# Moving the text gather, U1's mean, the residuals and b2 in a fused embedding, attention and FFN kernel

### Which function is being tuned?

```python
# x: (2, 1, 1024, 256), x_txt: (2, 32) ids, D = 256, 16 heads of 16, m = 64
h = tanh(x @ W1 + b1); energy = h @ W2 + b2
img = (x * softmax(energy, axis=1)).sum(axis=1)     # softmax over an axis of one
h = concat([img, onehot(x_txt) @ w], axis=1)        # 1024 + 32 rows

n = layernorm(h)
q, k, v = n @ Wq.T + bq, n @ Wk.T + bk, n @ Wv.T + bv      # split in 16 heads
phi = lambda z: (exp(z @ orf.T / dk**0.25 - (z*z).sum(-1)/(2*sqrt(dk))) + 1e-6) / sqrt(m)
out = (phi(q) @ (phi(k).T @ v)) / (phi(q) @ phi(k).sum(rows))
h = h + out @ Wo.T + bo

n = layernorm(h)
return h + gelu(n @ U1 @ V1 + b1) @ U2 @ V2 + b2
```

### What does the change do?

The gather of the text rows is issued after the last chunk of rows has landed. U1's sum, mean and subtraction move behind the projections, with the mean in a bank of its own. The third tile of 8 rows is computed with 128 columns or rows in the output projection, the transposes and V2, its padding being zeros or ones that GpSimd sets. One residual product moves ahead of the normalisers, the other two stay behind the numerators. b2 is added by three identity products into the residual's bank, where V2 then adds too, in place of GpSimd's additions. The products of ones of the tail are dropped and some at the start. Ups and downs are interleaved, with four banks for the ups. One of three results is copied by ScalarE.

```diff
         rec = sb("rec", [P, KD, NB, 2])
-        att = sb("att", [P, KD, N2])
+        att = sb("att", [P, KD, TILES2 * P])
         st2 = sb("st2", [P, TILES2, 6])
...
         ve2 = sb("ve2", [P, TILES2])
-        yb = sb("yb", [P, TILES2, D])
         p_raw = sb("p_raw", [P, N2])
...
         act_ff = sb("act_ff", [P, FT, N2])
-        uT = sb("uT", [P, N2])
+        uT = sb("uT", [P, TILES2 * P])
         res = sb("res", [P, TILES2, D])
...
-        KVT_BANK, DEN_BANK, NUM_BANK = [1, 2], [6, 7], [4, 5]
-        R_BANK, X2_BANK, P_BANK, ROOT_BANK = [0, 3, 1], [2, 6, 7], 4, 5
-        F_BANK, U_BANK, Y2_BANK = [0, 3, 1, 2, 6, 7, 4], 5, [3, 1, 2]
-        IDLE2_BANK, IDLE3_BANK = 5, 2
+        KVT_BANK, DEN_BANK, NUM_BANK = [4, 5], [6, 7], [4, 5]
+        R_BANK, X2_BANK, P_BANK, ROOT_BANK = [1, 2, 0], [3, 6, 7], 4, 5
+        F_BANK, U_BANK = [3, 6, 7, 4], 5
+        U1_BANK = 2
...
         wkv_added, wq_added, u1_added = sem("wkv_added"), sem("wq_added"), sem("u1_added")
-        yb_ready, p_copied = sem("yb_ready"), sem("p_copied")
+        p_copied, pool_set = sem("p_copied"), sem("pool_set")
         u1_mean_done, u1_centred = sem("u1_mean_done"), sem("u1_centred")
...
+        def whole_cols(t):
+            return slice(t * P, (t + 1) * P)
...
-            pool.wait_ge(ids_safe, 1)
-            nc.gpsimd.indirect_dma_start(
-                out=xh[:, TXT_TILE, :], out_offset=None, in_=emb,
-                in_offset=bass.IndirectOffsetOnAxis(ap=idu[:, 0:1], axis=0)).then_inc(txt_gathered, 16)
...
             nc.gpsimd.memset(qphi[:, :, N2:N2P], 1.0).then_inc(pads_set, 1)
+            nc.gpsimd.memset(att[:, :, N2:TILES2 * P], 0.0)
+            nc.gpsimd.memset(uT[:, N2:TILES2 * P], 0.0)
+            nc.gpsimd.memset(rs2[:], 1.0).then_inc(pool_set, 1)
+            nc.gpsimd.memset(hb[:, TILES2 - 1, :], 0.0).then_inc(pool_set, 1)
...
+            def gather_txt():
+                pool.wait_ge(ids_safe, 1)
+                pool.wait_ge(x_in[CHUNKS - 1], 16)
+                nc.gpsimd.indirect_dma_start(
+                    out=xh[:, TXT_TILE, :], out_offset=None, in_=emb,
+                    in_offset=bass.IndirectOffsetOnAxis(ap=idu[:, 0:1], axis=0)).then_inc(txt_gathered, 16)
...
                 pool.wait_ge(out_in, 16)
+                pool.wait_ge(pool_set, 2)
                 for t, g in enumerate(OWN_TILES):
...
             rstd(1)
+            gather_txt()
             rstd(2)
...
                 nc.gpsimd.tensor_tensor(rs2[0:r, t:t + 1], ve2[0:r, t:t + 1], mhalf[0:r, 0:1], ALU.pow).then_inc(rstd2_ready, 1)
-            pool.wait_ge(rest_in, 16)
-            for t in range(TILES2):
-                r = ROWS2[t]
-                pool.wait_ge(y_copied, t + 1)
-                nc.gpsimd.tensor_tensor(yb[0:r, t, :], y2[0:r, t, :], b2r[0:r, :], ALU.add).then_inc(yb_ready, 1)
...
                 act.wait_ge(wo_done, t + 1)
-                r = ROWS2[t]
-                nc.scalar.activation(y2[0:r, t, :], ps[0:r, R_BANK[t], 0:D], ACT.Copy).then_inc(y_copied, 1)
+                nc.scalar.activation(y2[:, t, :], ps[:, R_BANK[t], 0:D], ACT.Copy).then_inc(y_copied, 1)
...
                 r = ROWS2[t]
-                nc.scalar.activation(y2T[:, :, own_cols(t)], halves(ps[:, X2_BANK[t], 0:KD * r]), ACT.Copy).then_inc(y2T_ready, 1)
+                nc.scalar.activation(y2T[:, :, own_cols(t)], halves(ps[:, X2_BANK[t], 0:KD * P])[:, :, 0:r], ACT.Copy).then_inc(y2T_ready, 1)
...
                                      bias=b1f[:, FORDER[i]:FORDER[i] + 1]).then_inc(gelu_ready, 1)
+            act.wait_ge(y_done, 2)
+            nc.scalar.activation(res[:, 1, :], ps[:, R_BANK[1], 0:D], ACT.Copy).then_inc(fin_ready[1], 1)
...
                 dve.wait_ge(mean_done, 2)
+                for k in range(KD):
+                    nc.vector.tensor_tensor(wq[:, k, :], wq_raw[:, k, :], ps[:, rotation_bank(("mean", 1)), 0:D], ALU.subtract).then_inc(centred, 1)
+            def centre_u1():
                 dve.wait_ge(u1_mean_done, 1)
                 for k in range(KD):
-                    nc.vector.tensor_tensor(wq[:, k, :], wq_raw[:, k, :], ps[:, rotation_bank(("mean", 1)), 0:D], ALU.subtract).then_inc(centred, 1)
-            def centre_u1():
-                dve.wait_ge(rest_in, 16)
-                for k in range(KD):
-                    nc.vector.tensor_tensor(u1c[:, k, :], u1[:, k, :], ps[:, rotation_bank(("mean", 1)), D:D + P], ALU.subtract).then_inc(u1_centred, 1)
+                    nc.vector.tensor_tensor(u1c[:, k, :], u1[:, k, :], ps[:, U1_BANK, D:D + P], ALU.subtract).then_inc(u1_centred, 1)
...
             project(("kv", 5))
-            add_halves(u1_sum, u1, rest_in, u1_added)
             centre_queries()
-            centre_u1()
             project(("txt", 8))
...
             project(("kv", 7))
+            add_halves(u1_sum, u1, rest_in, u1_added)
             query_eps(0)
+            centre_u1()
...
                 dve.wait_ge(num_done, hh + 1)
-                nc.vector.tensor_tensor(att[:, hh, :], ps[:, NUM_BANK[hh], 0:N2], rden[:, hh, 0:N2], ALU.mult).then_inc(att_ready, 1)
+                nc.vector.tensor_tensor(att[:, hh, 0:N2], ps[:, NUM_BANK[hh], 0:N2], rden[:, hh, 0:N2], ALU.mult).then_inc(att_ready, 1)
...
             dve.wait_ge(u_done, 1)
+            dve.wait_ge(pool_set, 2)
             nc.vector.tensor_copy(uT[:, 0:P], ps[:, U_BANK, 0:P]).then_inc(u_ready, 1)
...
-            for t in range(TILES2):
+            for t in (0, 2):
                 r = ROWS2[t]
-                dve.wait_ge(yb_ready, t + 1)
                 dve.wait_ge(y_done, t + 1)
-                nc.vector.tensor_tensor(res[0:r, t, :], ps[0:r, Y2_BANK[t], 0:D], yb[0:r, t, :], ALU.add).then_inc(fin_ready[t], 1)
+                nc.vector.tensor_copy(res[0:r, t, :], ps[0:r, R_BANK[t], 0:D]).then_inc(fin_ready[t], 1)
...
                     pe.wait_ge(centred, 2 * KD)
-                    pe.wait_ge(u1_centred, KD)
                 else:
...
             def u1_mean():
-                mean_of(u1_sum, u1_added, ps[:, rotation_bank(("mean", 1)), D:D + P]).then_inc(u1_mean_done, 1)
+                mean_of(u1_sum, u1_added, ps[:, U1_BANK, D:D + P]).then_inc(u1_mean_done, 1)
...
             pe.wait_ge(ones_set, 1)
-            keep_busy(12 * P)
+            keep_busy(8 * P)
             spread_bias()
-            keep_busy(2 * P)
+            keep_busy(P)
             hidden(0)
...
             query_mean()
-            u1_mean()
             turn(5)
...
             sums(8)
+            def residual(t):
+                pe.wait_ge(hb_ready, t + 1)
+                nc.tensor.matmul(ps[:, R_BANK[t], 0:D], idn[:], hb[:, t, :], start=True, stop=False, skip_group_check=True)
...
             key_sums(ksum, P, True, False)
+            u1_mean()
             score(7)
...
-            def residual(t):
-                r = ROWS2[t]
-                nc.tensor.matmul(ps[0:r, R_BANK[t], 0:D], idn[0:r, 0:r], hb[0:r, t, :], start=True, stop=False, skip_group_check=True)
+            residual(0)
...
+            pe.wait_ge(phi_ready, len(SCORES))
             turn_sums(0, 1)
...
             numerators(1)
-            pe.wait_ge(hb_ready, 3)
-            for t in range(TILES2):
-                residual(t)
+            pe.wait_ge(u1_centred, KD)
+            residual(1)
+            pe.wait_ge(kvm_ready, 2)
+            residual(2)
...
                 pe.wait_ge(att_ready, k + 1)
-                ins = nc.tensor.matmul(ps[0:ROWS2[t], R_BANK[t], 0:D], att[:, k, own_cols(t)], wo[:, k, :],
-                                       start=False, stop=k == KD - 1, skip_group_check=True)
+                ins = nc.tensor.matmul(ps[:, R_BANK[t], 0:D], att[:, k, whole_cols(t)], wo[:, k, :],
+                                       start=False, stop=False, skip_group_check=True)
                 if k == KD - 1:
...
+            pe.wait_ge(pool_set, 2)
             for k in range(KD):
...
                 pe.wait_ge(y_copied, t + 1)
-                r = ROWS2[t]
                 for k in range(KD):
-                    ins = nc.tensor.transpose(ps[:, X2_BANK[t], k * r:(k + 1) * r], y2[0:r, t, k * P:(k + 1) * P], idn[0:r, 0:r])
+                    ins = nc.tensor.transpose(ps[:, X2_BANK[t], k * P:(k + 1) * P], y2[:, t, k * P:(k + 1) * P], idn[:])
                 ins.then_inc(y_turned, 1)
+            def add_bias(t):
+                pe.wait_ge(rest_in, 16)
+                pe.wait_ge(y_copied, t + 1)
+                nc.tensor.matmul(ps[:, R_BANK[t], 0:D], idn[:], b2r, start=False, stop=False, skip_group_check=True)
...
                 pe.wait_ge(rstd2_ready, t + 1)
-                r = ROWS2[t]
-                ins = nc.tensor.matmul(ps[:, ROOT_BANK, own_cols(t)], rs2[0:r, t:t + 1].to_broadcast([r, P]), idn[0:r, 0:r], start=True, stop=True)
+                ins = nc.tensor.matmul(ps[:, ROOT_BANK, own_cols(t)], rs2[:, t:t + 1].to_broadcast([P, P]), idn[:, 0:ROWS2[t]], start=True, stop=True)
                 if t == TILES2 - 1:
...
```

(36 more changed lines are left out.)

### Where does the old version spend its time?

The page is one execution under the profiler, slowest core; times in us unless marked ns, Lnnn a source line. Parts: engine busy times, 40 slices in busy tenths (PEclk is TensorE's granted clock), DMA queues, the critical chain, the costliest instruction groups (busy, mean ns, idle before and its releaser), DMA issues.

```text
span 86.1 us, 1862 instructions; the slowest of 8 cores (83.7 to 86.1 us)
## 1 busy us (share of the span) xinstructions
PE 75.2 (87%) x766; PEld 48.6 (56%) x766; DVE 36.6 (43%) x117; ACT 30.1 (35%) x57; POOL 27.2 (32%) x34
## 2 busy tenths in 40 slices
PE   5999459998999999960899999997968999999970
PEld 5986324454388766530567664775535455987430
DVE  0300359188580789599562031230047906320061
ACT  0600230030544905040504554553443825307600
POOL 2150000300300050599999998400000002760000
PEclk9999985899999999999999999999999999999999
DMA  0689898899970000000000000000000000000003
GB/s 6 169 220 144 75 119 139 257 306 386 315 307 5 4 0 8 0 0 0 0 8 0 0 0 0 8 0 4 8 0 0 0 0 0 8 0 0 0 0 126
DMA packets 2810, 5.64 MB, mean 65 GB/s; under 512 B 457, under 2 KB 1233, under 8 KB 2674
## 3 DMA queue, kind: packets, MB, share of 16 engines
q1 hardware_dynamic: 2464, 5.32, 24.0%
q0 software_dynamic: 48, 0.13, 1.5%
q10 hardware_dynamic: 290, 0.07, 0.5%
HBM read 5.25 MB, written 0.27 MB: 64 GB/s over the span
## 4 chain that ended last, share of the span: by engine, by line
PE 51%; DMA 17%; DVE 13%; issue 9%; ACT 3%; SPq 2%; POOL 2%; DVEq 0%; POOLq 0%
DMA xh<-in_xrow 17%; PE ps L815 8%; PE ps L905 5%; PE ps L1052 4%; PE ps L910 3%; DVE sc L607 3%; PE ps L1102 3%; PE ps L931 3%; PE ps L831 2%; ACT kphi L446 2%; PE ps L764 2%; PE ps L1098 2%; PE ps L1023 2%; POOL rs L353 2%; PE ps L1071 2%
## 5 line engine op out<-in xcount | busy, mean ns | idle before, releaser
L815 PE MATMUL ps<-wkv,xT 128*128 128x512 f32 x32 | 16.9, 654 | 0.8 <-DVE wkv L553 0.8
L446 ACT ACTIVATE kphi<-ps 128x1024 f32<-128x1024 f32 (+1 forms) x9 | 9.2, 1027 | 14.8 <-PE ps L910 14.8
L353 POOL TENSOR_TENSOR rs<-vw,mhalf 128x2 f32<-128x2 f32 (+1 forms) x5 | 3.4, 674 | 27.2 <-DVE vw L601 27.2
L362 POOL TENSOR_TENSOR ksum<-ksum,kphi 128x1024 f32<-128x1024 f32 (+1 forms) x5 | 10.8, 2170 | 0.7 <-ACT kphi L446 0.3
L815 PEld LDWEIGHTS ps<-wkv,xT 128*128 128x128 f32 x32 | 6.0, 205 | 6.6 <-issue 3.9
L764 PE MATMUL ps<-ones 128*128 128x128 f32 x46 | 8.9, 350 | 1.0 <-POOL ones L336 1.0
L764 PEld LDWEIGHTS ps<-ones 128*128 128x128 f32 x46 | 7.9, 254 | 2.2 <-issue 1.2
L616 DVE SCALAR_TENSOR_TENSOR kvt<-ps,sc,bkv 128x512 f32<-128x512 f32 x8 | 5.8, 749 | 5.5 <-PE ps L815 5.4
L390 POOL TENSOR_TENSOR rs<-ve,mhalf 128x1 f32<-128x1 f32 (+1 forms) x3 | 1.7, 561 | 18.2 <-DVE ve L739 18.2
L905 PE MATMUL ps<-orf,ks 32*128 32x128 f32 x128 | 5.8, 296 | 0.6 <-ACT kphi L446 0.6
L905 PEld LDWEIGHTS ps<-orf,ks 32*128 32x128 f32 x128 | 4.3, 185 | 3.4 <-issue 2.2
(11 more groups left out here) (129 smaller groups left out, 113.7 us busy)
## 6 DMA issues: line engine op xcount, KB each, us to landing
restw<-in_rest_w SPq DMA_DIRECT2D x1, 1220.0 KB, 9.6
xT<-in_xcol SPq DMA_DIRECT2D x4, 256.0 KB, 11.4
xh<-in_xrow SPq DMA_DIRECT2D x4, 256.0 KB, 9.3
kvw<-in_kv_w SPq DMA_DIRECT2D x1, 512.0 KB, 8.3
qryw<-in_qry_w SPq DMA_DIRECT2D x1, 384.0 KB, 6.9
outw<-in_out_w SPq DMA_DIRECT2D x1, 384.0 KB, 6.7
out<-res SPq DMA_DIRECT2D x2, 128.0 KB
tokw<-in_tok_w SPq DMA_DIRECT2D x1, 129.5 KB, 2.6
```

Of the source, the lines that this page charges most:

```text
L353: nc.gpsimd.tensor_tensor(rs[:, cols], vw[:, 1, cols], mhalf[:, cols], ALU.pow).then_inc(rstd_ready, 1)
L362: nc.gpsimd.tensor_tensor(ksum[0:r], a, kphi[0:r, slot(g), :, :, 0:P], ALU.add).then_inc(ksum_ready, 2 if before == 1 else 1)
L446: nc.scalar.activation(by_pair, ps[0:r, S_BANK:S_BANK + PPH, 0:KD * P].rearrange("p j (k m) -> p j k m", k=KD), ACT.Exp).then_inc(phi_read ...
L815: ins = nc.tensor.matmul(ps[:, rotation_bank(e), 0:2 * D], halves(xT_chunk(CHUNK_OF[g]))[:, k, tile_cols(g)], wkv[:, k, :], start=k == 0, ...
```

### How long did it take before?

| | before |
|---|---|
| median of 3 runs | 88.09 us (88.04 to 89.12) |
| the profiled execution's own time | 87.88 us |
| its span, slowest core | 86.1 us (cores 83.7 to 86.1) |
| TensorE matmul busy | 75.2 us (87%) |
| VectorE, ScalarE, GpSimd busy | 36.6, 30.1, 27.2 us |
| DMA moved | 5.64 MB, of it 0.13 MB by the software queue of the gather |
| chain that ended last | TensorE 51%, DMA 17%, VectorE 13% |

### What did the forecast say?

Loads were to bound the start up to 17.5 us, TensorE's wait for U1's sum the middle, and product chains the tail. Terms 0.8 + 2.0 - 0.2 + 0.5 + 0.4 + 0.1 = 3.6 us take 88.1 to 84.5 us, range 83.2 to 86.0.

### Did it help?

The kernel now needs 2.4% less time.

| | before | after |
|---|---|---|
| median | 88.09 us (87.96 to 89.12, 5 runs) | 86.00 us (85.28 to 86.23, 5 runs) |
| ratio | | 0.9755, 95% interval 0.972 to 0.9791 |
| profiled execution, its span | 87.88 us, 86.1 us | 85.28 us, 83.5 us |
| spans of its eight cores | 83.7 to 86.1 us | 78.8 to 83.5 us |

What follows compares the result with a forecast made beforehand.

Steps and rivals of the forecast that it cites:

- U1's sum left TensorE's path: Middle: TensorE sits idle 3.0 us waiting for U1's sum; taking U1 out was to save 2.0 us.
- The loads: Up to 17.5 us: the early gather shares the DMA engines with the loads; issuing it later was to save 0.8 us.
- The feared late gather: Strongest way to miss: gather lands at 33 us, holds VectorE before the fifth projection 3 us or more; ends at 87.5 us.
- The tail: From the residual products to the last result: residual 0.5, filling against bias products 0.4, ScalarE's copy 0.1 us saved.
- The residual moved ahead: Before the output projection: one of three residual products, 1.58 us together, moves into an idle stretch, saving 0.5 us.
- The interleaving of ups and downs: Tail: interleaving was to gain nothing, since eight GELUs of 0.39 us set that stretch.
- The stretch from the output projection to the first GELU: Tail: filling products of 0.77 and 0.64 us go, bias products of about 0.53 us each come; net gain 0.4 us.
- The copy of one result by ScalarE: End of the tail: one result copied by ScalarE was to save perhaps 0.1 us.
- Padding: Third tile's products: padding changes weights, not the 256 moving columns, so no time was counted for it.

### Why the prediction of 84.5 us met 86.0 us

The direction was forecast, but the 3.6 us of gain turned out 2.1 us, and the measured time is the last value of the range, 83.2 to 86.0 us. That it lies inside is luck: the sum left out a loss of 3.35 us and made its largest gain 2.5 us too small, and the two errors cancel for the most part. Most other terms have the wrong size too.

**Main cause of the gain: U1's sum left TensorE's path. Right in place, too small in size.** The prediction gave it 2.0 us, the idle time between two marks in the trace. Moving U1 alone in the kernel before brought it from 88.03 to 83.54 us (ratio 0.9481). Of these 4.5 us, 2.36 us are the wait with U1's work around it (TensorE's idle time there fell from 2.98 to 1.34 us): on cores whose clock does not fall, 25.09 us from the evacuation of tile 5's projection to the first masked key sum became 22.73 us. The second part is what the wait did to the clock. On five of eight cores the granted clock fell behind it (0.79 from 36 to 44 us on core 5), and there the same stretch took 26.0 to 26.7 us. The prediction was made from the trace of core 2, which had no dip there. The stall had come from an addition of two SBUF tensors on VectorE while GpSimd added key features: it took 1.74 us for 128 columns and ended 0.15 us behind GpSimd's sum. By the Trainium skill's page "SBUF — State Buffer", section "SBUF: two separate sides", the port pair that both engines use is held by one of them for a whole instruction; the 1.74 us agree with that, and so do the 2.31 us of a two-column multiplication that started 0.07 us behind a GpSimd sum and ended 0.01 us behind its end.

**Main cause of the shortfall, missing from the sum: the shorter filling at the start.** The change also cuts the products of ones (a filling whose result nobody uses) ahead of the first hidden layer from 12 to 8 and from 2 to 1, and the prediction put that at nothing, without a reason. With them put back the changed kernel took 82.65 instead of 86.00 us, so the cut costs 3.35 us. TensorE is at 1.2 GHz at first: the first sixteen records of ones take 3.78 us, 0.24 us each, against 0.11 us each in the tail of the kernel before. With 12 products (24 records, 5.2 us on core 3) it reaches the first hidden layer at 2.4 GHz on all eight cores of the profiled execution: 1.03 us. With 8 the filling ends at 4.7 us, and on some cores that layer takes 1.91 us, or it starts fast and the granted clock falls to 0.50 from 8 us on, behind a wait of 0.98 us for its rows. Where the clock is still low at the second hidden layer, at 16 to 17 us, which then takes 1.74 to 1.91 us instead of 1.03, the core reaches tile 5's projection at 38.6 to 40.2 us instead of about 36. Two cores of the changed kernel with a slow first layer (1.91 us) but a fast second one (1.03 us) reach it at 36.2 and 36.5 us. Each execution of the changed kernel had one or more cores with a span of 83.5 us or more. The page "TensorE: Matmul & The Clock Gate" of the Trainium skill, section "What's actually happening", says that the throttled state is the default and that activity releases it. By that rule a shorter filling can leave the start slow, and the runs agree.

**The loads: wrong.** The gather behind the loads was to save 0.8 us. With the gather back at the start the changed kernel took 86.20 us against 86.00, less than the runs resolve. The share of bytes, 8%, was taken as a share of time, but the slowest cores are held by TensorE's clock at that point, and on others the stretch up to tile 5's projection is no shorter (34.9 to 36.5 us with the early gather, 34.6 to 36.6 without). The feared late gather did not happen either: issued at 23.9 us on core 5, it landed 3.9 us later, ahead of the text statistics at 30.7 us, as forecast.

**The tail: about the right total, by wrong parts.** It was to gain 1.0 us and gained 1.2 us from key sum to last result. The residual moved ahead gave the 0.5 us that were forecast (1.58 to 1.06 us). The interleaving of ups and downs was to cost nothing, since the GELUs set the stretch; instead it starved them, and first GELU to last down went from 3.81 to 4.68 us. With four banks the next two ups stood behind a down, and such a down takes 0.66 us on the chain, against 0.32 us in a row of eight (2.57 us in the kernel before). The stretch from the output projection to the first GELU, with filling products out and bias products in, was to gain 0.4 us and gained 1.07 us (5.96 to 4.89 us). With b2, banks and order put back, the kernel took 84.80 us, 1.2 us less than the changed one; the traces place 0.87 us of it in the GELU stretch and 0.3 us between the key sum and the first GELU (12.42 against 12.11 us), where the bias products stand. The copy of one result by ScalarE, priced at 0.1 us, changed nothing from the last down to the last result (1.97 us with and without). Padding was to change nothing, because the moving columns stay 256; it shortened the output projection (six products, twelve records) from 3.22 to 2.83 us, measured with nothing else changed. The page "TensorEngine Tiling (Array Packing)" of the Trainium skill, "Key Properties", says that switching the tiling mode drains the engine. The longer downs between ups of another shape, and the 0.39 us, agree with that; that a product with 8 columns counts as another mode is not shown beyond the gaps in the weight loads.

**The sum that the runs give.** Three kernels lie on the way from 88.1 to 86.0 us. Moving U1 alone brought 83.5 us (4.5 us less). All other parts of the change without the shorter filling brought 82.65 us (0.9 us less, where the prediction had 1.8 us). The shorter filling brought 86.0 us (3.35 us more).

**What stays open.** Wait and dip explain 3.3 to 4.0 of the 4.5 us that U1 alone brought, as the trace of the kernel before has them. In its executions one or more cores mostly show a mean clock of 0.96 with spans near 86 us; with U1 moved, none of 32 cores is below 0.996. The profiled execution of the kernel before has no such core, but one of the changed kernel with U1's sum put back has: the clock falls during the wait and is low from 36 to 43 us, and the stretch takes 27.4 us, 4.6 us more than 22.7. That would account for the 4.5 us; it isn't shown in the kernel before itself. In its profiled execution the slowest core, 86.1 us, had started late instead (38.5 us at tile 5's projection, after a wait of 2.1 us for rows and a clock of 0.73 from 13 to 18 us). With U1 moved no profiled core starts late, and how much of the 4.5 us is such chance at the start is open. The bias products, the interleaving and the copy were put back together; their shares come from the traces alone.

### What carries over to other kernels?

Price what a change takes away at the start, too: a few products without a result had TensorE at 2.4 GHz when the work began, and saving five of them cost more than the rest of the change, U1 apart, could give: 3.35 against 0.9 us. A wait of TensorE costs its length plus what its clock does behind it, so look at the granted clock of all cores, not of the one on the page, and undo each part alone, since here one move was worth twice the whole. In a stretch that a chain of activations sets, keep the producer ahead of them before interleaving anything, and count changes of a product's shape as time.

### What did the runs show of the hardware that was not expected?

- A core can run its products at half speed while the record of the granted clock shows 1.00: two products of 128x256 (four records) took 1.91 us instead of 1.03 at 7.3 us and again at 17.2 us, on a core with a mean of 1.000. These windows of that core, with the gather early, show 1.00 throughout; the durations have to be read beside the clock:

```profile
8.00:13.00 5.00, 4.76 (x13) 1.00 0.88 129
13.00:18.00 5.00, 4.39 (x6) 1.00 0.91 252
```

- Six products (twelve records) with 128 columns of weights take 2.83 us; with two of them at 8 columns they take 3.22 us.
- An addition of two 128-column tensors from SBUF took 1.74 us on VectorE during a GpSimd sum of 2.17 us, and 0.71 us in another place. The 0.71 us are no undisturbed time: on core 5 the addition started at 52.53 us, again during a GpSimd sum, and again ended 0.15 us behind it, at 53.24 us. An addition of twice the width (256 columns) took 0.42 us with GpSimd idle. So most of the 1.74 us is waiting.
